# First feed-forward of a two-layer transformer block as a written-out four-row pipeline, with changed step orders in both attentions

**Profiler page.** One profiled execution on the slowest core, in us unless ns is written; L12 is line 12 of the kernel. 1 busy time (PEld: TensorE's weight loads), 2 busy tenths in 40 slices (PEclk: granted clock), 3 DMA queues, 4 the chain that ended last, 5 costly groups with the idle time before them and its releaser, 6 DMA issues.

```text
span 1103.8 us, 14044 instructions
## 1 busy us (share of the span) xinstructions
PE 896.8 (81%) x4360; PEld 653.9 (59%) x4360; DVE 734.3 (67%) x1648; ACT 560.2 (51%) x1403; POOL 461.5 (42%) x398
## 2 busy tenths in 40 slices
PE   4888799999999999997444555699950899999898
PEld 2556578777877788765221334466630677777676
DVE  6783967688768775314677447688859666666554
ACT  2333455556555655757343434333317676667653
POOL 0104654475537453400444511599951345544100
PEclk9999899999999999999555567699965899999999
DMA  5100000000000000301300000200002000000001
GB/s 205 48 0 15 15 25 34 24 15 25 34 25 15 24 16 10 139 1 61 139 1 0 0 29 0 72 19 24 15 1 86 1 9 6 9 6 1 1 1 38
DMA packets 16076, 32.73 MB, mean 30 GB/s; under 512 B 6032, under 2 KB 9360, under 8 KB 14992
## 3 DMA queue, kind: packets, MB, share of 16 engines
q1 hardware_dynamic: 16016, 31.98, 8.7%
HBM read 30.93 MB, written 1.05 MB: 29 GB/s over the span
## 4 chain that ended last, share of the span: by engine, by line
PE 55%; DVE 17%; POOL 10%; issue 9%; ACT 6%; ACTq 1%; DVEq 1%; POOLq 0%; DMA 0%; SPq 0%
PE ps L1658 10%; PE ps L1938 5%; PE ps L1688 4%; PE ps L1651 4%; POOL ish L655 4%; PE ps L1715 4%; PE ps L1673 3%; PE ps L1973 3%; PE ps L2027 3%; PE ps L1692 2%; PE ps L1731 2%; PE ps L1702 2%; PE ps L1946 2%; PE ps L1953 2%; DVE df L1165 2%
## 5 line engine op out<-in xcount | busy, mean ns | idle before, releaser
L1658 PE MATMUL ps<-yhi,whi 128*128 128x512 f32 x192 | 90.5, 471 | 20.2 <-DVEq L1183 10.2
L1658 PE MATMUL ps<-yhi,wlo 128*128 128x512 f32 x192 | 78.3, 408 | 0.0
L1658 PE MATMUL ps<-ylo,whi 128*128 128x512 f32 x192 | 77.5, 404 | 0.0
L692 POOL TENSOR_TENSOR ish<-ish,tabs 128x512 f32<-128x512 f32 x28 | 35.6, 1270 | 88.7 <-DVE ish L1567 88.7
L547 POOL TENSOR_TENSOR rshq<-rshq,tabqs 128x512 f32<-128x512 f32 x16 | 20.6, 1288 | 119.7 <-DVE rshq L1182 119.7
L518 POOL TENSOR_TENSOR nf<-nf,nb 128x256 f32<-128x256 f32 x24 | 22.9, 954 | 104.7 <-DVE db L1139 104.7
L1673 PE MATMUL ps<-wo,ot 128*128 128x256 f32 x256 | 60.7, 380 | 0.7 <-ACT ot L782 0.7
L996 ACT ACTIVATE ps<-ps 128x384 f32<-128x384 f32 x64 | 25.6, 422 | 66.4 <-PE ps L1901 66.4
L777 ACT ACTIVATE pta<-ps 128x512 f32<-128x512 f32 x32 | 19.2, 600 | 74.4 <-PE ps L1702 74.4
L1165 DVE RECIPROCAL df<-df 128x256 f32<-128x256 f32 x32 | 56.1, 1753 | 1.1
L1053 ACT ACTIVATE pt<-ps 128x384 f32<-128x384 f32 x64 | 31.6, 495 | 49.5 <-PE ps L1946 49.5
(11 more groups left out here) (339 smaller groups left out, 2903.1 us busy)
## 6 DMA issues: line engine op xcount, KB each, us to landing
wst<-in_wset SPq DMA_DIRECT2D x16, 384.0 KB, 3.0
hw<-in_hw SPq DMA_DIRECT2D x1, 4608.0 KB, 14.3
ust<-in_w SPq DMA_DIRECT2D x3, 1024.0 KB, 5.0
wvst<-in_wv SPq DMA_DIRECT2D x4, 512.0 KB, 3.8
wo<-in_wo SPq DMA_DIRECT2D x8, 256.0 KB, 2.7
wtern<-in_w SPq DMA_DIRECT2D x2, 1024.0 KB, 5.8
wi<-in_wi SPq DMA_DIRECT2D x16, 128.0 KB, 2.1
kt<-in_kt SPq DMA_DIRECT2D x4, 256.0 KB, 4.5
```

The lines of the kernel that those rows point to most:

```text
L1658: last = pe.matmul(out_[:, :], wt[x][:, c, mt * P:(mt + 1) * P], yt[:, c, w * HALF:(w + 1) * HALF], start=(m == 0), stop=(m == 5))
```

**Starting point.**

- median of 3 runs: 1103.45 us (1101.25 to 1105.93)
- profiled execution: time, span: 1105.61 us, 1103.8 us
- PE (TensorE) busy: 896.8 us, 81%
- DVE (VectorE) busy: 734.3 us, 67%
- ACT (ScalarE) busy: 560.2 us, 51%
- POOL (GpSimd) busy: 461.5 us, 42%
- mean granted TensorE clock: 0.892 of full speed
- chain that ended last: PE 55%, DVE 17%, POOL 10%, issue 9%, ACT 6%

**Computes.**

```python
def _L0_cond2_ref(r, k, v, w, u, time_emb):      # same form as the other three gates
    ...
    _, (nf, df) = lax.scan(step, init, (ekv_t, ek_t))
    _, (nb, db) = lax.scan(step, init, (ekv_t, ek_t), reverse=True)
    ...
    base = jax.nn.sigmoid(r) * (num / jnp.maximum(den, 1e-08))
    return base * (0.8 + 0.2 * tf)

def _L0_ffn_ref(x, w1, b1, gamma, beta, w2, b2):
    ...
    def activation_quant(x):
        scale = 127.0 / jnp.clip(jnp.max(jnp.abs(x), axis=-1, keepdims=True), EPS, None)
        return jnp.clip(jnp.round(x * scale), -128.0, 127.0) / scale
    def weight_quant(w):
        scale = 1.0 / jnp.clip(jnp.mean(jnp.abs(w)), EPS, None)
        return jnp.clip(jnp.round(w * scale), -1.0, 1.0) / scale
    def bitlinear(x, w, b):
        return jnp.einsum('bsd,fd->bsf', activation_quant(x), weight_quant(w)) + b
    ...
    h = bitlinear(x, w1, b1)
    h = jax.nn.gelu(h, approximate=False)
    h = layernorm(h, gamma, beta)
    return bitlinear(h, w2, b2)

x = x + _L0_attn_ref(_L0_cond_ref(x, ...), ...)
x = x + _L0_ffn_ref(_L0_cond2_ref(x, ...), ...)
x = x + _L1_attn_ref(_L1_cond_ref(x, ...), ...)
x = x + _L1_ffn_ref(_L1_cond2_ref(x, ...), ...)
return x
```

**Change tried.** In the first feed-forward the hardware loop and the common skewed body are replaced by written-out loops, with an order of steps of its own for each engine. The long row hb has four buffers instead of two, the per-tile scalars six instead of four. VectorE no longer takes MAGIC away (yq and hq are gone): TensorE transposes the shifted values in 32-bit floats, and ScalarE takes MAGIC away when it copies out of PSUM. VectorE no longer adds the bias b1: ScalarE builds a 128x128 diagonal of 1/scale, TensorE multiplies it with b1 into the same PSUM banks as the up projection (two 32-bit products of 512 columns per tile), and GELU reads PSUM with the scale. The up projection has one pair of banks, and the transposed row is two banks that are copied separately. The latent products are put behind rounds 3 to 10, one each. GpSimd keeps the two affine products of 1024 columns and the inverse root, with the affine part of tile i - 1 ahead of the inverse root of tile i.

In layer-0 attention pv comes one chunk earlier in the first step of a pair, the split of the value weights comes later, the next weight set is loaded ahead of them, and the first split of set 2 follows chunk kA. In layer-1 attention both turns come before the next scores. Names of semaphores, and some of their signals that nobody waited for, are left out of the diff, as are lines taken away that the listing above shows.

```diff
@@ -180,13 +180,12 @@
         e = Arena(hw_end := at2 + H * 576 * 4)
         sga = e("sga", [P, NT, C])
         y = [e(f"y{x}", [P, C]) for x in range(2)]
-        yq = [e(f"yq{x}", [P, C], BF16) for x in range(2)]
         yqt = [e(f"yqt{x}", [P, KC, P], BF16) for x in range(2)]
-        hb = [e(f"hb{x}", [P, F]) for x in range(2)]
-        hq = [e(f"hq{x}", [P, F], BF16) for x in range(2)]
+        hb = [e(f"hb{x}", [P, F]) for x in range(4)]
+        dg = [e(f"dg{x}", [P, P]) for x in range(2)]
         hqt = [e(f"hqt{x}", [P, NF, P], BF16) for x in range(2)]
         xb = [e(f"xb{x}", [P, C]) for x in range(2)]
-        sm = [e(f"sm{x}", [P, 64]) for x in range(4)]
+        sm = [e(f"sm{x}", [P, 64]) for x in range(6)]
         assert e.at <= total // 64 * 64 - 8192
         e = Arena(hw_end)
         wfst = Arena(R0)("wfst", [P, KC, 464])
@@ -261,10 +260,7 @@
         out_bank = ps[7]
         up_bank, gate_bank, down_bank = ps[0:2], ps[2:4], ps[4:6]
-        qturn = [ps[x][:, 0:C // 2].bitcast(BF16) for x in range(2)]
-        turn2 = ps[2][:, :].bitcast(BF16)
-        ffn1 = [[ps[3], ps[4]], [ps[5], ps[6]]]
-        ffn2 = [ps[7], ps[7]]
+        yq_turn, up_rows, row_turn, down_rows = ps[2], ps[3:5], ps[5:7], ps[7]
         fturn, fproj, fout = ps[0:2], ps[2:4], ps[4:6]
         in_x, in_par, in_tab, in_tok = (sem("in_" + n) for n in ("x", "par", "tab", "tok"))
...
@@ -343,7 +338,7 @@
         FIRST_SUMS = ((ps[4], ps[5]), (ps[6], ps[7]))
-        LATENT = {2: (0,), 3: (1,), NT: (2, 3, 4, 5), NT + 1: (6, 7)}
+        LATENT = {i: (i - 3,) for i in range(3, 11)}
         def skewed(eng, body, chain=None, k=0):
@@ -433,12 +428,12 @@
             weight_set(2)
             for p in range(NP - 1):
                 weight_set(2 * p + 3)
+                if p < NP - 2:
+                    weight_set(2 * p + 4)
                 if p % 2 == 0 and p < NP - 2:
                     sp.wait_ge(s_wvhi, p // 2 + 1)
                     sp.wait_ge(s_wvlo, p // 2 + 1)
                     sp.dma_start(wvst[:, :, :], a["wv0"][p // 2 + 1]).then_inc(in_wv, 16)
-                if p < NP - 2:
-                    weight_set(2 * p + 4)
                 if p:
                     sp.wait_ge(s_out_chunk, 4 * p)
                     sp.dma_start(wo[(p + 1) % 2][:, :, :], a["wo0"][p + 1]).then_inc(in_wo[(p + 1) % 2], 16)
@@ -571,8 +566,6 @@
                         if more:
                             rope_sum(p + 1, 1, 0)
                             rope_sum(p + 1, 1, 1)
-                        if p % 2 == 0 and p < NP - 2:
-                            split_wv(p // 2 + 1)
                         if p == NP - 2:
                             gp.wait_ge(s_gtok, 2 * GATED)
@@ -584,25 +577,37 @@
                     if s == 3:
                         if p < NP - 2:
                             split_w(2 * p + 4)
+                        if p % 2 == 0 and p < NP - 2:
+                            split_wv(p // 2 + 1)
                         if p + 1 < GATED:
                             gate_adds(6 + 2 * p, 0)
             barrier(gp, 1)
             gp.wait_ge(in_e, 64)
...
+            def x_plus_bias(t):
+                if t >= 2:
+                    gp.wait_ge(e_x2, t - 1)
+                gp.tensor_tensor(xb[t % 2][:, :], xtok[:, t, :], b2b[:, :], ALU.add).then_inc(e_xb, 1)
+            def inverse_root(t):
+                gp.wait_ge(e_ve, t + 1)
+                gp.tensor_tensor(sm[t % 6][:, 9:10], sm[t % 6][:, 8:9], half[:, 0:1], ALU.pow).then_inc(e_rstd, 1)
+            def affine(t):
+                gp.wait_ge(e_z, t + 1)
+                ch.step(gp.tensor_tensor(hb[t % 4][:, :], hb[t % 4][:, :], gamb[:, :], ALU.mult))
+                gp.tensor_tensor(hb[t % 4][:, :], hb[t % 4][:, :], betb[:, :], ALU.add).then_inc(e_beta, 1)
+            for i in range(NT + 2):
+                if 0 <= i - 1 < NT:
+                    affine(i - 1)
+                if i < NT:
+                    inverse_root(i)
+                if 0 <= i - 2 < NT:
+                    x_plus_bias(i - 2)
             gp.wait_ge(f_w, 1)
             gp.tensor_tensor(wflo[:, :, :], wfst[:, :, :], wfhi[:, :, :].bitcast(F32), ALU.subtract).then_inc(f_wlo, 1)
             barrier(gp, 2)
@@ -870,7 +875,8 @@
                         for kind, w in FIRST_CHUNKS[10:]:
                             if kind not in ("rq", "rk"):
                                 evict(-1, kind, w)
-                        split_w(2)
+                            if kind == "kA":
+                                split_w(2)
                     if s in (0, 2) and p < GATED:
                         gate_exp(4 + 2 * p + s // 2)
                     for c in todo[-1:]:
@@ -879,10 +885,10 @@
                         evict(p, *c)
                     if s == 0 and p < NP - 1:
                         split_w(2 * p + 3)
-                    if s == 1 and p % 2 == 0 and p < NP - 2:
-                        split_wv(p // 2 + 1)
                     if s == 2 and p < NP - 2:
                         split_w(2 * p + 4)
+                    if s == 2 and p % 2 == 0 and p < NP - 2:
+                        split_wv(p // 2 + 1)
                     if p == NP - 2 and s in (1, 3):
                         ternary_abs(s // 2)
                     if p == NP - 1 and s in (0, 2):
@@ -901,38 +907,76 @@
                 else:
                     act.activation(wvo[:, 2 * (n - 4):2 * (n - 4) + 2, :].rearrange("p a b -> p (a b)"), bank[:, :], ACT.Copy).then_inc(s_hwc, 1)
...
+            def quantise(t):
+                act.wait_ge(e_scale, t + 1)
+                act.activation(y[t % 2][:, :], y[t % 2][:, :], ACT.Copy, bias=MAGIC, scale=sm[t % 6][:, 2:3]).then_inc(e_q, 1)
+            def diagonal(t):
+                act.wait_ge(e_inv, t + 1)
+                if t >= 2:
+                    act.wait_ge(e_h, t - 1)
+                act.activation(dg[t % 2][:, :], ident[:, :], ACT.Copy, scale=sm[t % 6][:, 4:5]).then_inc(e_dg, 1)
+            def turned_y(t):
+                act.wait_ge(e_qt, t + 1)
+                if t >= 2:
+                    act.wait_ge(e_h, t - 1)
+                act.activation(yqt[t % 2][:, :, :].rearrange("p a b -> p (a b)"), yq_turn[:, 0:C], ACT.Copy, bias=-MAGIC).then_inc(e_qtc, 1)
+            def gelu(t):
+                act.wait_ge(e_h, t + 1)
+                if t >= 4:
+                    for h in range(2):
+                        act.wait_ge(e_qt2[h], t - 3)
+                for n in range(2):
+                    last = act.activation(hb[t % 4][:, n * 512:(n + 1) * 512], up_rows[n][:, :], ACT.Gelu, scale=sm[t % 6][:, 3:4])
+                last.then_inc(e_gelu, 1)
+            def normed(t):
+                act.wait_ge(e_nm, t + 1)
+                act.activation(hb[t % 4][:, :], hb[t % 4][:, :], ACT.Identity, bias=sm[t % 6][:, 10:11],
+                               scale=sm[t % 6][:, 9:10]).then_inc(e_z, 1)
+            def quantise_row(t):
+                act.wait_ge(e_scale2, t + 1)
+                act.activation(hb[t % 4][:, :], hb[t % 4][:, :], ACT.Copy, bias=MAGIC, scale=sm[t % 6][:, 18:19]).then_inc(e_q2, 1)
+            def turned_row(t, h):
+                act.wait_ge(e_qt2[h], t + 1)
+                if t >= 2:
+                    act.wait_ge(e_y2, t - 1)
+                act.activation(hqt[t % 2][:, 4 * h:4 * h + 4, :].rearrange("p a b -> p (a b)"), row_turn[h][:, :], ACT.Copy,
+                               bias=-MAGIC).then_inc(e_qtc2[h], 1)
+            for t in range(NT):
+                act.activation(sga[:, t, :], xtok[:, t, :], ACT.Tanh, scale=0.5).then_inc(e_sig, 1)
+            for i in range(NT + 3):
+                if i < NT:
+                    quantise(i)
+                    diagonal(i)
+                if 0 <= i - 1 < NT:
+                    normed(i - 1)
+                if i < NT:
+                    turned_y(i)
+                if 0 <= i - 2 < NT:
+                    quantise_row(i - 2)
+                if i < NT:
+                    gelu(i)
+                for h in range(2):
+                    if 0 <= i - 2 < NT:
+                        turned_row(i - 2, h)
+                for n in LATENT.get(i, ()):
+                    latent_copy(n)
+                if i == NT:
                     act.wait_ge(in_f, 16 * 7)
                     act.activation(wfhi[:, :, :], wfst[:, :, :], ACT.Copy).then_inc(f_w, 1)
...
             barrier(act, 2)
             def fsteps(t, x, on):
...
@@ -1374,49 +1418,64 @@
                 return dve.scalar_tensor_tensor(dst.rearrange("p (l n) -> p l n", l=2), src.rearrange("p (l n) -> p l n", l=2), 1.0,
                                                 fac.rearrange("p l t n -> p l (t n)"), ALU.add, ALU.mult)
...
+            def first_row(t):
+                dve.wait_ge(e_sig, t + 1)
+                if t >= 2:
+                    dve.wait_ge(e_qt, t - 1)
+                ch.did(gated(y[t % 2][:, :], sga[:, t, :], t, 0, t // 2))
+            def first_scale(t):
+                ch.wait()
```

(150 more changed lines are left out.)

**Predicted.** It took VectorE's some 8 us per tile, raised to about 9.5 us for TensorE's clock, as the first feed-forward's pace. Savings of 22 us there, about 5 us from latent products and 0 to 2 us from attentions gave 1076 us, range 1062 to 1092.

**Effect.** New time over old: 0.9507, so faster.

The changed kernel takes 1049.91 us (median of 4, 1047.29 to 1050.16) against 1103.89 us before (median of 4): ratio 0.9507, 95% interval 0.9481 to 0.9532, so 54 us less. The profiled execution has a span of 1048.4 us and a mean granted TensorE clock of 0.934 (0.892 before).

The account below looks back on a forecast made before the run.

Parts of the forecast that it names:

- VectorE's bound: First feed-forward: VectorE's work without the removed passes is about 6.6 us per tile, some 8 us with an inverse-root wait.
- the addition for TensorE's clock: First feed-forward: TensorE's 6.4 us at full clock are 11.8 us at 0.54; with more clock granted, about 9.5 us per tile.
- this term: First feed-forward: seven tiles, each 9.5 us instead of 12.6 us, save 22 us.
- TensorE's work at 6.4 us per tile at full clock: First feed-forward: 3.7 us of present work, 1.6 us of bias products and about 1.1 us of 32-bit transposes.
- GpSimd's cycle of about 7.3 us: First feed-forward, per tile: 2.35 + 2.64 us of affine work, with the root and ScalarE's normalisation before it.
- Latent products and the end of the stage: End of the first feed-forward: latent products spread over the rounds save about 5 us.
- The attentions: Both attention layers: TensorE keeps its work and is nearly full; the new step orders bring 0 to 2 us.
- The way to the other side: Clock near 0.54, TensorE needing 13 us per tile, stalls in layer-1 attention: about 1110 us; chance of slower 0.04.

**Why the prediction was wrong: VectorE's bound held, the addition for TensorE's clock did not, and two terms were too small.**

The forecast was 1076 us, 28 us faster, with a range of 1062 to 1092 us; the kernel took 1049.9 us, 54 us faster than 1103.9 us, ratio 0.9507 (0.9481 to 0.9532).

**The main cause.** In the first feed-forward VectorE's round sets the distance of two tiles. The change took 3.2 us of passes over rows and two in-round waits for ScalarE (1.22 and 0.92 us) out of that round, and a full round fell from 12.95 to 7.64 us. From the first to the eighth inverse root the time fell by 88.3 - 51.3 = 37 of the 54 us. With a single pass of 1024 columns given back to VectorE (1.53 us of work) the round was 10.39 us and the kernel took 1069.4 instead of 1049.9 us. How much of the 5.3 us per round the removed waits bring by themselves was read from the timelines and not run alone.

Not all of the 37 us is this round. Three of the seven distances were full rounds before and give 17 us. The second and third were 16.4 and 15.2 us long, 5.7 us more than two full rounds, because TensorE's latent products stood in them at the lower clock and ScalarE's quantisation of y behind them; this excess is gone too. The last distance gives 4.0 us, the first nothing. (The sixth distance is 6.9 us after, where GpSimd sets it.) With the two latent products put back into these rounds of the changed kernel the distances stayed at 7.6 us, so it is the rest of the order, the clock, or both that hides them now; these two were not separated.

**The bound of VectorE: right.** The forecast first said that VectorE's work less the removed passes is 6.6 us per tile, and with a wait for the inverse root some 8 us. VectorE is busy 6.55 us of a round of 7.64 us, and 0.66 us is that wait. The forecast took busy time for work, which it is not in full: 1.4 us of the 6.55 are a wait for GpSimd inside the gating, told at the end. In the chain of waits after, the middle rounds run through VectorE and the inverse root alone (start us, us, what):

```profile
550.58 1.19 DVE sm L1440 x2
551.77 0.02 issue
551.79 0.22 DVE sm L1442
552.01 0.02 issue
552.04 0.16 DVE sm L1443
552.20 0.07 issue
552.27 0.56 POOL sm L596
552.83 0.02 issue
552.85 0.21 DVE sm L1449
553.06 1.14 DVE sm L1411
```

**TensorE's clock: the step that failed.** The forecast then raised 8 us to 9.5 us per tile, from a row of another stage with 82% busy and a clock of 0.84, as if TensorE would need a half-way clock and hold the rest up. Its own numbers did not give that: 6.4 us of TensorE work at a clock of 0.84 are 7.6 us, still below VectorE's 8. In the changed kernel TensorE was granted 0.97 over the full rounds, was busy 6.2 of 7.64 us per round (40.49 of 50 us), and was off the path. The tiles came 7.3 us apart in the mean, so this term is 37 us where 22 were forecast. The 0.84 is no price per tile either: in that row the clock is 0.50 from 850 to 865 us and 1.00 from 870 us on. The Trainium skill (TensorE: Matmul & The Clock Gate, section "What's actually happening") says the clock is granted by how busy TensorE has lately been, with one lower and one full level. The rows here agree: over full rounds it was granted 0.50 with TensorE 40% busy in the kernel before, 0.76 with 60% when idle products were added to it, and 0.97 with 81% busy in the changed kernel.

The forecast had put TensorE's work at 6.4 us per tile at full clock, which the 6.2 us bear out as a sum. Of its parts, the two bias products take 1.98 us where 1.6 were forecast, and the eight 32-bit transposes of the long row 1.09 us, as estimated, though no row from before stood behind that estimate; the rest was put at 3.7 us and is about 3.1.

**The clock is a condition, not the main cause.** With six idle products per tile added to the kernel before, the stage was granted 0.75 instead of 0.54, the full rounds stayed at 13.0 us (0.76 instead of 0.50 in them), and the kernel took 1099.5 us, 0.27% less. What a low clock can do is take the gain away. Without its bias products the changed kernel had the same median, 1050.7 us, but in its profiled execution the clock was 0.72 over the full rounds and the execution took 1055.3 us. In 10 us of it at 1.2 GHz TensorE was 93% busy and VectorE 48%, and the last two distances of roots were 9.0 and 8.9 us instead of 6.9. With the bias products TensorE's 6.2 us per round at full clock would be some 12.4 us at half of it, an estimate, and nearly the 13.0 us of before.

**Four rows in flight: a small part.** With two buffers of the long row the kernel took 1053.3 us, 3.4 us more. GELU then waits 1.26 us per round for the turn of the row two tiles earlier, and in the changed kernel ScalarE had 0.8 to 1.5 us of idle time in a round to take it.

**GpSimd's cycle of about 7.3 us: about right.** It shows at the end, where VectorE has less to do: the last two distances of roots are 6.9 us, and the chain there runs root, VectorE's mean, ScalarE's normalisation, GpSimd's two products. So the kernel now sits 0.7 us above its next limit.

**Latent products and the end of the stage: undersized.** The forecast gave 5 us for spreading the latent products over the rounds. From the last root to the next stage it is 14.9 instead of 27.9 us. With the latent products put back where they were the kernel took 4.5 us more, and this stretch was 20.4 us. So their place is worth what was forecast, and the other 7.5 us were not in the sum. In the chain of waits before, the last tile needed ScalarE, VectorE, TensorE and ScalarE in turn behind four latent products, and the next stage stood behind two more:

```profile
626.15 5.10 PE ps L1809 x31
631.25 3.12 PE ps L1815 x15
634.37 0.02 issue
634.39 0.60 ACT wvo L902
634.99 1.04 ACT hb L926
636.03 0.02 issue
636.06 0.70 DVE hq L1416
```

Piece by piece against the chain with the latent products put back, about 3.2 us of the 7.5 are the same TensorE work in less time: the last two latent products take 1.88 instead of 3.63 us, the last down projection 0.99 instead of 1.89, the second block of latent products 2.62 instead of 3.12. The rest is the shorter row of steps. This is read from two chains and was not run alone.

**The attentions: undersized.** The forecast gave 0 to 2 us, since TensorE is nearly full there. With both orders put back the kernel took 1055.9 us, 6 us more. TensorE's mean busy share hid the start of layer 0, where it is 81% busy. There the chain before goes through ScalarE's copy, the split of the third weight set and GpSimd's difference before twelve products can start:

```profile
97.68 0.85 ACT whi L731
98.60 1.81 POOL wlo L534
100.41 0.14 issue
100.55 4.59 PE ps L1658 x12
```

TensorE waited 3.6 us there; after, the split follows chunk kA and this wait is gone. From the same block of products at about 90 us to the first residual it is 28.3 to 29.0 us in the three profiled runs with the old order and 24.2 us in the five with the new one, so the start is worth 4 to 5 us. From there to the end of layer-0 attention the runs with the new order take 396.1 to 397.3 us and those with the old one 396.6 to 398.0; this part is not clear of their spread. In layer 1, turning ahead of the scores brought little, but it brought something: 188.1 us from its first scores to the last feed-forward's first activation in all five runs with the new order, 188.7 to 188.9 us in the three with the old one. The same traces show a small loss that stays open: from the first feed-forward to these scores it is 212.7 to 214.1 us in all six runs with the new feed-forward and 211.6 to 211.7 us in the two with the old one.

**The way to the other side** was forecast for a clock that stays near 0.54 and 13 us per tile, about 1110 us. It did not come: over the whole stage the changed kernel was granted 0.91.

**What to carry to other kernels.**

Take the round of the engine that the chain runs through, line by line, from a timeline; sum its work and the waits that stay in it, and let other engines in only if their own sum at full clock is above it. A TensorE that is idle half of a round can take passes from the limiting engine nearly for free as long as it still fits in. It fitted in at full clock here and would hardly have at the lower one, so the granted clock of the new stage has to be checked in the trace. Break a mean clock of a stretch into its slices before using it as a price. Read a full-looking stage slice by slice at its start and end, since a single wait there, or side work placed ahead of the last tile, is on the path whole.

**What the runs showed of the hardware that was not expected.**

VectorE's gating of 256 columns, with two inputs from SBUF, takes 0.41 to 0.43 us when GpSimd is idle and 1.8 to 2.6 us when it starts inside one of GpSimd's products of 1024 columns (1.83 us in the round shown after, 2.44 us before, 2.58 us with the pass given back). In all eight profiled runs it then ends 0.27 to 0.29 us behind the end of that product, so it waits the product out. GpSimd's two products around that gating, after the change:

```profile
546.78 2.37 POOL L601 TENSOR_TENSOR hb<-hb,gamb 128x1024 f32<-128x1024 f32 x1 [0.91 <-ACT hb L942]
549.23 2.42 POOL L602 TENSOR_TENSOR hb<-hb,betb 128x1024 f32<-128x1024 f32 x1
```

The first ends at 549.15 us, the gating that started at 547.60 us ends at 549.43 us. This is also part of why the pass of 1.53 us given back to VectorE cost 2.75 us per round: it moved the gating to the start of the second product, which cost 0.75 us. It also means that a busy VectorE is not all work: 1.4 of the 7.64 us of a round now, and 2.0 of the 12.95 us before, are this waiting, counted as busy. The Trainium skill (GPSIMD Engine Reference, section "Specifications") says that GpSimd shares its SBUF interfaces with VectorE and that VectorE instructions with two SBUF inputs contend; the trace agrees.

Leaving out 18.8 us of TensorE's work did not make the kernel faster. In its profiled execution TensorE waited 0.87 and 2.23 us for ScalarE, and then came a stretch at the lower clock, in which the transposes of a row took 1.97 instead of 1.09 us. That the missing work caused the fall is not shown by one execution.
